# The second FFN joined to layer 1's attention and retention in one block, in an eight-core two-layer decoder kernel

### Which function is being tuned?

```python
x = x + _L1_attn_ref(_layernorm(x), ...)
x = x + _L1_xattn_ref(_layernorm(x), ctx_1024, ctx_1024, L1_xattn_Wq, L1_xattn_Wk, L1_xattn_Wv)
x = x + _L1_ffn_ref(_layernorm(x), L1_ffn_w_gate, L1_ffn_w_up, L1_ffn_w_down)

def fp4_quant_dequant(x):              # blocks of 16 along the last dimension
    xb = x.reshape(shape[:-1] + (shape[-1] // 16, 16))
    scale = jnp.maximum(jnp.max(jnp.abs(xb), axis=-1, keepdims=True) / 6.0, 1e-12)
    idx = jnp.searchsorted(_MID, jnp.abs(xb / scale))
    return (_GRID[idx] * jnp.sign(xb / scale) * scale).reshape(shape)

def fp4_linear(x, w):
    return jnp.einsum('bsk,nk->bsn', fp4_quant_dequant(x), fp4_quant_dequant(w))

def _L1_ffn_ref(x, w_gate, w_up, w_down):          # 256 -> 704 -> 256
    h = jax.nn.silu(fp4_linear(x, w_gate)) * fp4_linear(x, w_up)
    return fp4_linear(h, w_down)
```

### What does the change do?

`fp4_ffn` no longer opens a stage and a block. It is called from `own_batch` before that one's block, and returns one function for each engine, which the engine's program in `own_batch` calls at its end. Nothing is left between the two but waits on semaphores: on `r_added` (tiles whose residual add is done) and `w_copied` (weights in place). Its large buffers are no longer allocated; they are laid into slots 0 and 2 of `pt`, which held exponentials, and into `kpad`. The moments of the first pair are taken between the residual adds of tiles 0, 1 and those of tiles 2, 3. The first pair's `fp4_back` runs on VectorE; the second pair's stays on GpSimd. VectorE takes the second pair's moments after that. The dummy Silu at the head of the FFN's ScalarE program is gone; the one at the end of `own_batch` stays. The turns after it are as they were.

```diff
                 quantised_ffn(nc, ins, g)
                 own_batch(nc, ins, out, g)
-                fp4_ffn(nc, ins, out, g)
...
+        slots = [pt[:, i, :, :].rearrange("p r c -> p (r c)") for i in (0, 2)]
+        ffn = fp4_ffn(nc, ctx, out, g, (*slots, kpad[:, :, :, :].rearrange("p f e n -> p (f e n)")), w_copied, r_added)
+
         block = ctx.enter_context(nc.Block())
+
+        @block.sync
+        def _(sp):
+            ffn.sync(sp)
...
             rotate(1)
             root(1)
+            ffn.gpsimd(pool)
...
             act.activation(rms[:, 0, 0:1], half[:, 0:1], ACT.Silu)
+            ffn.scalar(act)
...
                     done.then_inc(ry_done, 1)
+            ffn.tensor(pe)
...
                     dve.scalar_tensor_tensor(xr, pb[bank][:, c:c + D], rstd[:, t:t + 1], xr, ALU.mult, ALU.add).then_inc(r_added, 1)
+                if n == 0:
+                    ffn.first_moments(dve)
+            ffn.vector(dve)
...
-        xh = sb("f_xh", [P, PAIR, D])
-        xa = sb("f_xa", [P, NB_X, BLOCK])
...
+    xh = lent(0, PAIR, D)
+    xa = lent(2, NB_X, BLOCK)
+    xm = lent(2, NB_X, BLOCK)
+    xq = lent(2, PAIR, D)
+    xs = sb("f_xs", [P, 3, NB_X])
+    xqt = lent(1, KT, PAIR * P)
+    gate = lent(0, PAIR, F)
+    h = lent(0, PAIR, F)
+    ha = lent(0, PAIR, F)
+    hm = lent(1, PAIR, F)
+    hs = lent(2, PAIR, 3, NB_H)
+    hq = lent(1, PAIR, F)
+    hqt = lent(1, PAIR, FT, P)
...
-            for i in range(2):
-                root(i)
-                quantised_x(i, first=i == 0)
-            pipelined(pool, turn)
...
+        root(0)
+        root(1)
+        quantised_x(1)
+        pipelined(pool, turn)
...
-            act.activation(gate[:, 0, 0:1], half[:, 0:1], ACT.Silu)
-            copy_xqt(0)
...
+        turn_x(0)
+        pe.wait_ge(w_copied, 3)
+        pe.wait_ge(r_added, TT)
+        pipelined(pe, turn)
...
+    def moments(dve, i):
+
+        dve.sem_inc(dve_passed.sem, 1)
+        if i < 2:
+            dve.wait_ge(r_added, PAIR * (i + 1))
+        for n in range(PAIR):
+            dve.bn_stats(stats[:, n, :], x[:, i * PAIR + n, :]).then_inc(bn.sem, 1)
...
-            for i in range(2):
-                moments(i)
-                normalise(i)
-                fp4_front(dve, x_job(i, first=i == 0))
-            pipelined(dve, turn)
...
+        normalise(0)
+        fp4_front(dve, x_job(0, first=True))
+        dve.wait_ge(x_step.sem, x_step.at(0, 7))
+        fp4_back(dve, xa[:, :, :], xm[:, :, :], xs[:, 1, :], xq[:, :, :].rearrange("p t (n k) -> p (t n) k", k=BLOCK),
+                 x_step.sem, x_step.at(0, 7))
+        moments(dve, 1)
+        normalise(1)
+        fp4_front(dve, x_job(1))
+        pipelined(dve, turn)
...
+    return Fp4Programs(sync, gpsimd, scalar, tensor, lambda dve: moments(dve, 0), vector)
```

More of the change, by code:

```diff
@@ L7 @@
+from collections import namedtuple
 from contextlib import ExitStack
@@ L101, in at @@
         return turn * self.per + k
+Fp4Programs = namedtuple("Fp4Programs", "sync gpsimd scalar tensor first_moments vector")
 class Stage(ExitStack):
@@ L2347, in fp4_back, with fp4_ffn @@
     eng.tensor_tensor(dst, a, scale.unsqueeze(2).broadcast_to([P, nb, BLOCK]), ALU.mult).then_inc(step, 1)
[L2350 removed]
+def fp4_ffn(nc, stage, out, g, room, w_copied, r_added):
     x, ident, half, pb, wg, wu, wd = (g[k] for k in ("own", "ident", "half", "banks", "wg", "wu", "wd"))
[L2353 to L2364, removed]
[L2365 to L2627 removed]
@@ new lines, in sb, with sem, lent @@
+    def sb(name, shape, dt=F32):
+        return stage.enter_context(nc.sbuf_tensor(name, shape, dt))
+    def sem(name, per=1):
+        return Tally(owned(nc, stage, "f_" + name), per)
+    taken = [0] * len(room)
+    def lent(i, *shape):
+        start, n = taken[i], math.prod(shape)
+        taken[i] = start + n
+        flat = room[i][:, start:start + n]
+        axes = "abc"[:len(shape)]
+        sizes = dict(zip(axes, shape))
+        return flat.rearrange("p (" + " ".join(axes) + ") -> p " + " ".join(axes), **sizes)
@@ new lines, in fp4_ffn @@
+    NB_X, NB_H = PAIR * D // BLOCK, F // BLOCK
+    stats = sb("f_stats", [P, PAIR, 6])
+    mv = sb("f_mv", [P, PAIR, 2])
+    var_eps = sb("f_var_eps", [P, PAIR])
+    rstd = sb("f_rstd", [P, PAIR])
+    xh = lent(0, PAIR, D)
[9 more added lines that the diff above has]
+    hs = lent(2, PAIR, 3, NB_H)
@@ new lines, in fp4_ffn @@
+    hq = lent(1, PAIR, F)
+    hqt = lent(1, PAIR, FT, P)
+    bn, aggr = sem("bn", PAIR), sem("aggr", PAIR)
+    eps_done, rstd_done, xh_done = sem("eps_done"), sem("rstd_done"), sem("xh_done")
+    x_step = sem("x_step", 9)
+    xq_turned, xqt_done = sem("xq_turned"), sem("xqt_done")
+    gate_done, up_done, silu_done, h_done = (sem(n, PAIR) for n in ("gate_done", "up_done", "silu_done", "h_done"))
+    h_step = [sem(f"h_step{n}", 9) for n in range(PAIR)]
+    hq_turned, hqt_done, y_done, added = (sem(n, PAIR) for n in ("hq_turned", "hqt_done", "y_done", "added"))
@@ new lines, in fp4_ffn, with pipelined, blocks, sync @@
+    stored = Tally(g["stored"], 16)
+    dve_passed, pool_passed = sem("dve_passed"), sem("pool_passed")
+    turns = TT // PAIR
+    half_f = F // 2
+    def pipelined(eng, turn):
+        for i in range(turns):
+            turn(i, first=i == 0, second=i == 1, before_last=i == turns - 2, last=i == turns - 1)
+    def blocks(ap):
+        return ap.rearrange("p (n k) -> p n k", k=BLOCK)
+    def sync(sp):
+        for i in range(0, turns):
+            sp.wait_ge(added.sem, added.at(i, PAIR))
+            sp.dma_start(tiles_of(out)[:, at(i * PAIR, PAIR), :], x[:, at(i * PAIR, PAIR), :]).then_inc(stored.sem, 16)
+        sp.wait_ge(stored.sem, 16 * turns)
@@ new lines, in gpsimd, with root, quantised_x, turn @@
+    def gpsimd(pool):
+        def root(i):
+            pool.wait_ge(aggr.sem, aggr.at(i, PAIR))
+            pool.sem_inc(pool_passed.sem, 1)
+            pool.tensor_scalar(var_eps[:, :], mv[:, :, 1], EPS, None, ALU.add).then_inc(eps_done.sem, 1)
+            pool.wait_ge(eps_done.sem, eps_done.at(i, 1))
+            pool.tensor_tensor(rstd[:, :], var_eps[:, :], half[:, 0:PAIR], ALU.pow).then_inc(rstd_done.sem, 1)
+        def quantised_x(i):
+            pool.wait_ge(x_step.sem, x_step.at(i, 7))
+            pool.wait_ge(xq_turned.sem, xq_turned.at(i - 1, 1))
+            fp4_back(pool, xa[:, :, :], xm[:, :, :], xs[:, 1, :], xq[:, :, :].rearrange("p t (n k) -> p (t n) k", k=BLOCK),
+                     x_step.sem, x_step.at(i, 7))
+        def turn(i, first=False, second=False, before_last=False, last=False):
+            if not (before_last or last):
+                root(i + 2)
+            for n in range(PAIR):
+                pool.wait_ge(h_step[n].sem, h_step[n].at(i, 7))
+                if not first:
+                    pool.wait_ge(hq_turned.sem, hq_turned.at(i - 1, n + 1))
+                fp4_back(pool, blocks(ha[:, n, :]), blocks(hm[:, n, :]), hs[:, n, 1, :], blocks(hq[:, n, :]),
+                         h_step[n].sem, h_step[n].at(i, 7))
+            if not (before_last or last):
+                quantised_x(i + 2)
+        root(0)
+        root(1)
+        quantised_x(1)
+        pipelined(pool, turn)
@@ new lines, in scalar, with copy_xqt, copy_hqt, turn @@
+    def scalar(act):
+        def copy_xqt(i):
+            act.wait_ge(xq_turned.sem, xq_turned.at(i, 1))
+            act.activation(xqt[:, :, :], pb[0][:, :].rearrange("p (k n) -> p k n", k=KT), ACT.Copy).then_inc(xqt_done.sem, 1)
+        def copy_hqt(i, n):
+            act.wait_ge(hq_turned.sem, hq_turned.at(i, n + 1))
+            act.activation(hqt[:, n, 0:4, :], pb[5][:, :].rearrange("p (f n) -> p f n", f=4), ACT.Copy)
+            act.activation(hqt[:, n, 4, :], pb[6][:, 0:P], ACT.Copy)
+            act.activation(hqt[0:FR[-1], n, 5, :], pb[6][0:FR[-1], P:2 * P], ACT.Copy).then_inc(hqt_done.sem, 1)
+        def turn(i, first=False, second=False, before_last=False, last=False):
+            for n in range(PAIR):
+                act.wait_ge(gate_done.sem, gate_done.at(i, n + 1))
+                for j in range(2):
+                    silu = act.activation(gate[:, n, half_f * j:half_f * (j + 1)], pb[1 + j][:, 0:half_f], ACT.Silu)
+                silu.then_inc(silu_done.sem, 1)
+                if not first:
+                    copy_hqt(i - 1, n)
+            if not last:
+                copy_xqt(i + 1)
+        copy_xqt(0)
+        pipelined(act, turn)
+        for n in range(PAIR):
+            copy_hqt(turns - 1, n)
@@ new lines, in tensor, with turn_x, turn_h, gate @@
+    def tensor(pe):
+        def turn_x(i):
+            pe.wait_ge(x_step.sem, x_step.at(i, 9))
+            for k in range(KT):
+                for n in range(PAIR):
+                    done = pe.transpose(pb[0][:, PAIR * P * k + P * n:PAIR * P * k + P * (n + 1)],
+                                        xq[:, n, P * k:P * (k + 1)], ident[:, :])
+            done.then_inc(xq_turned.sem, 1)
+        def turn_h(i, n, first=False):
```

(112 more changed lines are left out.)

102 lines of the change are left out of this document (removed).

### Where does the old version spend its time?

The page is one execution under the profiler, slowest core; times in us unless marked ns, Lnnn a source line. Parts: engine busy times, 40 slices in busy tenths (PEclk is TensorE's granted clock), DMA queues, the critical chain, the costliest instruction groups (busy, mean ns, idle before and its releaser), DMA issues. The chain is left out here.

```text
span 650.6 us, 9453 instructions; the slowest of 8 cores (645.7 to 650.6 us)
## 1 busy us (share of the span) xinstructions
PE 510.9 (79%) x3512; PEld 278.6 (43%) x3512; DVE 482.6 (74%) x958; ACT 242.4 (37%) x390; POOL 244.3 (38%) x230
## 2 busy tenths in 40 slices
PE   3989998987899899999465165988568789872895
PEld 3444544635346364646134122434233334442563
DVE  4167668886968969696989858688757989874672
ACT  3215244352343526344422055787420156101111
POOL 3004135170371706254633167476220054422341
PEclk9999999999799999999777568998759899987898
DMA  8612003031020101001000078100000000000000
GB/s 246 215 34 77 2 1 98 1 88 55 1 98 1 65 2 31 35 2 66 0 2 0 0 178 256 42 1 1 2 0 1 0 2 2 0 2 0 0 1 32
DMA packets 16003, 26.65 MB, mean 41 GB/s; under 512 B 3877, under 2 KB 10062, under 8 KB 15830
## 3 DMA queue, kind: packets, MB, share of 16 engines
q1 hardware_dynamic: 15958, 26.05, 13.1%
HBM read 24.98 MB, written 1.33 MB: 40 GB/s over the span
## 5 line engine op out<-in xcount | busy, mean ns | idle before, releaser
L474 POOL TENSOR_SCALAR_AFFINE_SELECT pt<-pt 128x1024 f32<-128x1024 f32 x64 | 71.4, 1138 | 158.8 <-ACT pt L561 158.6
L561 ACT ACTIVATE pt<-psum 128x1024 f32<-128x1024 f32 x64 | 62.1, 1022 | 55.8 <-PE psum L734 55.8
L1003 DVE TENSOR_REDUCE top<-psum 128x8 f32<-128x264 f32 (+3 forms) x64 | 50.2, 826 | 36.6 <-PE psum L705 36.4
L668 PE MATMUL psum<-wckv,xt 128*128 128x512 f32 x128 | 66.7, 658 | 0.8 <-ACT xt L533 0.8
L758 PE MATMUL psum<-pt,v 128*32 128x512 f32 x256 | 35.8, 633 | 20.0 <-POOL pt L474 10.5
L1408 POOL TENSOR_TENSOR h<-up,gate 128x512 f32<-128x512 f32 x32 | 40.8, 1293 | 18.1 <-ACT up L1573 12.2
L668 PEld LDWEIGHTS psum<-wckv,xt 128*128 128x128 f32 x128 | 37.9, 313 | 19.7 <-issue 10.2
L1567 ACT ACTIVATE gate<-psum,sw 128x512 f32<-128x512 f32 (+1 forms) x48 | 33.1, 692 | 18.1 <-PE psum L1530 13.5
L732 PE MATMUL psum<-qt,kpad 32*128 32x512 f32 x256 | 37.8, 660 | 2.1 <-ACT pt L561 2.1
L1883 POOL TENSOR_SCALAR_AFFINE_SELECT d_pt<-d_pt 128x512 f32<-128x512 f32 x16 | 15.7, 1006 | 52.5 <-ACT d_pt L1927 52.5
L1033 DVE STREAM_TRANSPOSE nt<-psum 128x512 f32<-128x512 f32 x32 | 22.6, 706 | 15.2 <-PE psum L758 15.2
(11 more groups left out here) (353 smaller groups left out, 1107.4 us busy)
## 6 DMA issues: line engine op xcount, KB each, us to landing
xin<-in_x SPq DMA_DIRECT2D x8, 512.0 KB, 6.3
ctx_t<-in_ctx_t SPq DMA_DIRECT2D x8, 512.0 KB, 5.8
xres<-in_x_mirrored SPq DMA_DIRECT2D x8, 512.0 KB, 4.9
rot<-in_rot SPq DMA_DIRECT2D x1, 1024.0 KB, 12.6
raw_weight<-in_l0f_down SPq DMA_DIRECT2D x1, 704.0 KB, 8.4
f_raw<-in_l1f_down SPq DMA_DIRECT2D x1, 704.0 KB, 10.1
raw_weight<-in_l0f_gate SPq DMA_DIRECT2D x1, 640.0 KB, 8.0
raw_weight<-in_l0f_up SPq DMA_DIRECT2D x1, 640.0 KB, 4.8
```

Of the source, the lines that this page charges most:

```text
L474: pool.affine_select(out=p, in_=p, pattern=[[0, 2], [1, S]], compare_op=ALU.is_ge, fill=0.0, base=1, channel_multiplier=-CF).then_inc(mask ...
L561: act.activation(pt[:, n % 2, 2 * i:2 * i + 2, :], quad[:, 2 * i:2 * i + 2, :], ACT.Exp, scale=D ** -0.5)\
L668: last = pe.matmul(KV[:, :], xt[:, k, i:i + CF * (NC - 1) + 1:CF], wckv[:, i, k, :], start=i == 0 and k == 0, stop=i == CF - 1 and k == KT ...
L1003: last = dve.tensor_reduce(top[:, t, :, 2 * f:2 * f + 2], quad[:, :, OFF[t]:OFF[t] + 2 * nk].rearrange("p r (e k) -> p r e k", e=2), AX.X, ...
```

### How long did it take before?

| | |
|---|---|
| median of 3 runs | 655.52 us (652.18 to 657.09) |
| the profiled execution's own time | 652.33 us |
| its span on the slowest core | 650.6 us (cores: 645.7 to 650.6) |
| TensorE matmul, VectorE, ScalarE, GpSimd busy | 510.9, 482.6, 242.4, 244.3 us |
| last residual add of the retention to first operation of the FFN | 590.73 to 592.03 us of the span |
| end of the last operation of the FFN on VectorE | 647.36 us |
| granted TensorE clock, 585 to 592 us | 1.00 |
| the same, 592 to 596 us | 0.63 |
| the same, 596 to 602 us | 0.50 |
| the same, 602 to 612 us | 0.77 |
| the same, 612 to 651 us | 0.96 |

### What did the forecast say?

The prediction took one dependent chain through the seam between the two blocks to set the time where the change acts; 3.6 + 1.1 = 4.7 us saved, 655.5 - 4.7 = 650.8 us, range 647.3 to 654.0.

### What happened to the run time?

Change in run time: -0.47%.

| | before | after |
|---|---|---|
| median, 19 runs each | 655.6 us | 652.42 us |
| ratio of the times, 95% interval | | 0.9953 (0.9937 to 0.9969) |
| span of the profiled execution, its cores | 650.6 us (645.7 to 650.6) | 650.6 us (643.8 to 650.6) |
| VectorE, GpSimd busy | 482.6, 244.3 us | 476.6, 242.1 us |
| last residual add's end to TensorE's first transpose | 10.61 to 10.62 us on eight cores | 5.84 to 5.85 us on eight cores |

A forecast was written before the change was run, and what follows sets the result against it.

The forecast's parts named there:

- The seam: Chain from last residual add to TensorE's first transpose: normalisation 3.6 us earlier, first quantisation's back 1.1 us shorter, together 4.7 us.
- the second pair costs nothing: Second pair's work starts about 1.4 us later relative to the first's; VectorE's 3.25 us idle before its first product absorbs this.
- everything behind the first transpose moves up by the full 4.7 us: After TensorE's first transpose: all work starts 4.7 us earlier, and no later work shrinks.
- The clock loss behind the seam: TensorE's gate projection, 4.37 us against 2.53 for the equal up projection: loss stays although idle time shrinks to about 7 us.
- the 2 us that were held open as a further gain: At the gate projection: were the lower-clock loss gone, some 2 us more would be won, giving about 648.8 us.
- the forecast's slower case: Second pair reaches TensorE late and the clock falls again in the last turn: about 657.5 us; slower by over 1%: 0.05.

### Why the time came out in the range, and the gain smaller than forecast

The main cause of the 3.1 us (ratio 0.9953, 0.9937 to 0.9969) is the shorter dependent chain at the seam between retention and FFN. From the end of the last residual add to TensorE's first transpose of the FFN it took 10.62 us before and 5.84 after, on each of the eight cores to within 0.01 us. The 4.78 us have three parts. With the first pair's moments moved back behind the last add, and all else as after the change, the chain took 8.17 us: their place between the adds is worth 2.33 us. With the first pair's last two quantisation steps back on GpSimd it took 6.87 us: their place on VectorE is worth 1.03. The remaining 1.42 us, by subtraction, are the end of one block and stage and the start of the next; that part was not taken back by itself, but with the moments late they followed the last add at once, where VectorE had sat idle for 1.31 us before.

The forecast was 650.8 us, in a range of 647.3 to 654.0; 652.42 were measured. The range reached 3.2 us above the forecast and so held even a gain of 1.5 us: that the time fell into it says little of the mechanism. The gain of 4.7 us lies outside the measured 2.0 to 4.1. The steps of the forecast, one by one:

- **The seam, forecast at 4.7 us, was right.** It rested on two steps. The moments and the root fit into the 2.15 us in which VectorE waited for TensorE, so the normalisation follows the last add at once; this and the end of the block gave 2.33 + 1.42 = 3.75 us, 3.6 were forecast. Two operations of 0.69 us on VectorE in place of 1.26 and 1.06 us and a hand-over on GpSimd gave 1.03 us, 1.1 were forecast. The Trainium skill, "Trainium Architecture — The Big Picture", section "The five engines, in one table", has GpSimd at half of VectorE's speed for streaming elementwise work. The trace agrees roughly, with 1.8 and 1.5 times: 1.26 us against 0.69 for the same subtraction, 1.06 against 0.69 for the multiplication.
- **That the second pair costs nothing was right.** VectorE still sat idle for 2.0 to 3.3 us before the first product, though it had the two more operations ahead of the second pair. But this room comes from the low clock. With 6 unused matmuls in TensorE's idle time the clock stayed up on five cores, and on these nothing of the room was left: VectorE was still at the second pair's quantisation, and the first product came 6.54 us after the first transpose in place of 6.46.
- **That everything behind the first transpose moves up by the full 4.7 us was wrong.** This is the step that failed. It put nothing for what lies behind: the last transposes and the last down projection grew by 0.71 us on the mean of the cores, and the end of the kernel by 0.39 (both below).
- **The clock loss behind the seam was taken to stay, and it did not go away.** TensorE's idle time went from 11.54 to 6.8 us, and the clock fell all the same, so the 2 us that were held open as a further gain did not come. First transpose to first product took 8.97 us before and 9.37 after, as means of eight cores. With TensorE's idle time filled by matmuls of no use and the clock at 1.00 on every core it took 6.46 us, so the low clock costs 2.5 us there before and 2.9 after. That the loss grew with the change is not shown: the cores vary from 8.65 to 9.62 us before and from 8.62 to 9.90 after, and two further kernels, one with the seam of before and one with that of after, had means of 9.08 and 9.16.
- **A fall of the clock in the last turn was named, but only in the forecast's slower case, with a late second pair and 657.5 us.** The second pair was not late. The fall is there in both kernels: the third down projection takes 4.7 us in place of 2.95, behind an idle time of 2.52 us. New is that on two of eight cores the clock did not come back until the last down projection was nearly over, which then took 5.2 to 5.3 us in place of 3.05. That is 2.9 us on such a core and 0.71 on the mean. It weighs more than its share where the slowest core has it, as that core sets the time: here the slowest was one of the two (650.6 us), and the slowest core without it had a span of 649.2. With TensorE kept busy in that idle time the clock did not fall, the third down projection took 2.95 us on all cores and the last 3.05, and the kernel was at a ratio of 0.993 (0.9904 to 0.9956) to the one before.
- **Not foreseen: the last clear of semaphores.** The joined stage clears 71 semaphores at the end and not 20, and the end of the kernel took 3.62 us in place of 3.23. Sixty unused semaphores added to the kernel before gave 3.61 to 3.74 us: shown. The 51 more are those that the kernel before cleared at the seam. How much of the 1.42 us won there was that clear, and so was only moved to the end, no run shows.

The sum is -4.78 + 0.40 - 0.06 + 0.71 + 0.39 = -3.34 us on the mean core of the two profiled executions, close to the measured 3.1. Over all executions that the ratios count and whose cores are on record the mean span fell by 3.0 us, from 650.1 to 647.1. The forecast time of 650.8 us missed by 1.6. Of these, 0.39 are the clear, which is shown; the 0.71 of the late clock and the 0.40 behind the seam are the clock in one profiled execution of each kernel, and how much of them every execution pays stays open.

How much the clock can weigh is seen where the seam's gain was smallest. With the moments late the chain was still 2.44 us shorter than before, and the kernel was not faster (ratio 1.0, 0.9963 to 1.0036): in its profiled execution three of the eight cores had the late clock at the end, with 58.1 us from last add to last VectorE operation against 53.9 to 55.2 on the others.

What stays open is why the late clock at the end strikes some cores. In the eight profiled kernels there are 64 cores. On six of them the last down projection took 5.2 to 5.3 us, and on just these the first product came 9.83 to 10.0 us after the first transpose; on the 58 others it came 9.7 us after or sooner, and none had it. So it goes with a late return of the clock after the seam, some 32 us earlier. In the three kernels with the joined seam and nothing filled in, six of 24 cores had it; before the change none of eight, and with more semaphores none of eight. With unused matmuls at the seam none of 16 had it, and their first products came early, 8.21 us after the first transpose or sooner. That the timing behind the seam is the cause, and that the change in the seam makes it likelier, is only argued: 16 and 24 cores, from so few executions, can differ by chance.

### What carries over to other kernels?

Where one block ends in work that its last engine waits for, look for the next block's first small, dependent steps (moments, a root) and put them into that wait; here this paid more than the missing barrier did. Expect no more than the chain sheds when TensorE stands idle at the seam: here it resumed at the lower clock after 11.54 us of idle time and after 6.8, and the saved idle time did not buy the clock back. Count the semaphores that a joined stage clears at the very end, where nothing hides the clear. Hold the clock in the books as a term of its own, for each idle time of TensorE behind the change, and read it on all cores, since one core with a late clock sets the time.

### What did the runs show of the hardware that was not expected?

- A clock that has fallen can stay down through work: after an idle time of 2.52 us it came back within the third down projection on six of the eight cores after the change, while on the slowest core after the change it was at 0.50 from 636 to 644 us and at 0.55 from 644 to 646, with TensorE busy for 8.99 of the 10 us from 636 on. The Trainium skill, "TensorE: Matmul & The Clock Gate", section "What's actually happening", has two levels, 1.2 GHz when idle and 2.4 GHz when busy; in the rows the windows stand at 0.50 or 1.00, or between them where a change falls inside, which agrees as to the levels. As to when, these rows differ: the lower level went on for 8 us and more with TensorE mostly busy, and the measurement decides.
- The same idle time does not always bring a fall. In seven of the eight profiled kernels TensorE stood idle for 2.52 or 2.53 us ahead of the third down projection on every core. On 55 of these 56 cores the projection then took 4.40 to 4.71 us; on one, with 12 unused matmuls at the seam, it took 3.02, with the clock at 1.00 from 628 us on.
- The clock also fell without a long idle time ahead of it: with 5.31 us of filling matmuls, then 1.61 us idle, the transposes and 0.78 us idle, three of eight cores fell to 0.50 in the gate projection (4.08 to 4.30 us in place of 2.60). With 10.46 us of filling right up to the transposes none did.
- One matmul of 128x512 in f32 took 0.87 us at the upper level (10.46 us for 12), and shows as two instructions in the trace (x24).
- Clearing 60 more semaphores at the end of a stage costs about 0.45 us (3.68 against 3.23 on average).
